# New per-engine orders of work, finer waits, another layout of x in memory, and a moved product in a Mamba, RWKV and mixture-of-experts layer

## The edit

1. On all four computing engines the order of calls in the Mamba phase is another, and in the body the steps beside the units stand at other places. The MoE units themselves are the same.
2. Linked groups (statistics, the taps of the convolution, routing, reciprocal square roots, numerator and denominator, the decay of the state) are split in single instructions that stand in the lists by themselves. Each waits for a semaphore of its own in place of the wait right behind the instruction ahead of it. Some semaphores of the Mamba phase are counted on in the body.
3. `x` lies in memory as sequence, partition, tile, feature, so that one partition's row is one piece of 2 KB where it was four of 512 bytes. The host rearranges it, as it does the other inputs.
4. The receptance `(e_r + 1)` is multiplied with the reciprocal, in PSUM, where it was multiplied with the numerator in SBUF; a product of numerator and reciprocal follows as before.

```diff
+            def tap(s, b, back):
+                before = (TAPS - 2) * (CONV_BLOCKS // 2 * s + b // 2)
+                if back == 1:
+                    dve.wait_ge(tap0_done, CONV_BLOCKS * s + b + 1)
+                else:
+                    dve.wait_ge(tapped[b % 2], before + back - 1)
...
-            statistics(0)
             copy_wq()
             turn_q(0)
             turn_q(1)
+            statistics(0)
+            moments(0)
             statistics(1)
+            epsilons(0)
+            moments(1)
             turn_q(2)
+            rms_norm_first()
+            epsilons(1)
+            residuals(0)
             statistics(2)
-            rms_norm_first()
+            turn_q(3)
+            moments(2)
+            tap(0, 0, 1)
+            tap(0, 0, 2)
+            tap(0, 0, 3)
+            tap(0, 1, 1)
...
-                xr = io["x"].rearrange("s (c p) d -> s p c d", p=P)
...
-                    act.dma_start(x[:, TPS * s:TPS * (s + 1), :], xr[s]).then_inc(x_in[s], 16)
+                    act.dma_start(x[:, TPS * s:TPS * (s + 1), :], io["x"][s]).then_inc(x_in[s], 16)
...
+            def scale_recip(s):
+                dve.wait_ge(er_ready, at_start["er_ready"] + s + 1)
+                dve.wait_ge(recip_ready, 2 * (s + 1))
+                nc.vector.scalar_tensor_tensor(recip[:, :], e_r[:], 1.0, recip[:, :], ALU.add, ALU.mult).then_inc(scaled, 1)
+
             def attend(s):
                 dve.wait_ge(num_ready, s + 1)
-                dve.wait_ge(er_ready, s + 1)
-                link(nc.vector.scalar_tensor_tensor(num[:], e_r[:], 1.0, num[:], ALU.add, ALU.mult))
-                dve.wait_ge(recip_ready, 2 * (s + 1))
+                dve.wait_ge(scaled, scaled_0 + s + 1)
                 nc.vector.tensor_tensor(att[:], num[:], recip[:], ALU.mult).then_inc(att_ready, 1)
...
+                elif here == (20, 0):
+                    route_weigh(2, 1)
+                    sample("a", 1)
+                elif here == (20, 1):
+                    moments("a", 1)
+                    route_total(2, 2)
+                    route_total(2, 3)
+                elif here == (20, 2):
+                    route_weigh(2, 2)
+                    epsilon("a", 1)
+                elif here == (21, 0):
+                    epsilon_a(1)
+                elif here == (21, 1):
+                    divide(0, 0)
+                    divide(0, 1)
+                elif here == (21, 2):
+                    scale_recip(0)
+                    attend(0)
...
-        "x": a[A + "x"],
+        "x": a[A + "x"].reshape(SEQS, TPS, P, P).transpose(0, 2, 1, 3),
```

More of the change, by code:

```diff
@@ L422, in _ @@
             weigh_x(1)
+            weigh_x(2)
+            weigh_x(3)
+            gate_w_out(1)
+            gating(0)
+            decay_x(0)
             skip_x(2)
-            decay_x(0)
+            gating(1)
             decay_x(1)
-            gating(0)
             decay_x(2)
+            rms_g(0)
+            rms_g(1)
+            decay_x(3)
+            rsqrt_var(3)
+            add_skip(2)
+            decay_x(4)
+            decay_x(5)
+            weigh_x(4)
+            gating(2)
@@ L574, in turn_q @@
                                         ALU.mult).then_inc(q_roped, 1)
-            def taps(s, b):
+            def tap(s, b, back):
                 t0, t1 = SEQ * s, SEQ * (s + 1)
[L578 to L586, removed]
+                before = (TAPS - 2) * (CONV_BLOCKS // 2 * s + b // 2)
[3 more added lines that the diff above has]
+                    dve.wait_ge(tapped[b % 2], before + back - 1)
+                ins = nc.vector.scalar_tensor_tensor(
+                    xbc[:, b, t0 + back:t1], conv_ps[b % 2][:, 0:SEQ - back],
+                    col(core, "conv_w", TAPS * b + TAPS - 1 - back), xbc[:, b, t0 + back:t1],
+                    ALU.mult, ALU.add)
+                if back < TAPS - 1:
+                    ins.then_inc(tapped[b % 2], 1)
+                else:
+                    ins.then_inc(conv_done, 1)
             def add_dt_bias():
@@ L728, in _ @@
-            taps(1, 0)
+            turn_q(3)
[4 more added lines that the diff above has]
+            tap(0, 1, 1)
+            epsilons(2)
+            tap(0, 1, 2)
+            tap(0, 1, 3)
+            turn_q(4)
+            tap(0, 2, 1)
+            tap(0, 2, 2)
+            tap(0, 2, 3)
+            tap(0, 3, 1)
+            statistics(3)
+            tap(0, 3, 2)
+            tap(0, 3, 3)
+            tap(1, 0, 1)
+            moments(3)
@@ L729, in _ @@
+            tap(1, 0, 2)
+            tap(1, 0, 3)
+            epsilons(3)
+            tap(1, 1, 1)
+            tap(1, 1, 2)
+            tap(1, 1, 3)
+            tap(1, 2, 1)
+            tap(1, 2, 2)
+            tap(1, 2, 3)
             residuals(1)
-            taps(1, 1)
-            taps(1, 2)
-            taps(1, 3)
+            tap(1, 3, 1)
+            tap(1, 3, 2)
+            tap(1, 3, 3)
             add_dt_bias()
-            taps(2, 0)
+            tap(2, 0, 1)
+            tap(2, 0, 2)
@@ L749, in _ @@
+            tap(2, 2, 2)
+            tap(2, 2, 3)
+            joining(0)
+            mixing(1)
+            tap(2, 3, 1)
+            tap(2, 3, 2)
+            tap(2, 3, 3)
+            weigh_decay()
+            tap(3, 0, 1)
             joining(1)
+            residuals(2)
             mixing(2)
+            tap(3, 0, 2)
+            tap(3, 0, 3)
+            closing(0)
             new_state(0)
-            taps(3, 1)
+            tap(3, 1, 1)
+            new_state(1)
             carried_early(2)
-            new_state(1)
@@ L1289, in _ @@
             warm_up(4)
+            keep_warm(0)
             centre_wq()
@@ L1413, in _ @@
             within(9)
-            project_out(6)
+            turn_g(7)
             add_state(9)
+            products(10)
+            turn_tok(14)
             carry(10)
-            products(10)
-            turn_g(7)
-            seg_sums(10)
+            add_state(10)
+            carry(11)
+            turn_tok(15)
             project_out(7)
+            seg_sums(11)
+            seg_sums(12)
+            products(11)
+            within(10)
             turn_g(8)
-            turn_tok(14)
@@ L1423, in _ @@
[L1423 to L1424 removed]
+            add_state(11)
+            seg_sums(13)
+            products(12)
             project_out(8)
[L1426 to L1436 removed]
+            seg_sums(14)
+            seg_sums(15)
             within(11)
@@ L1438, in _ @@
             products(13)
+            turn_g(9)
+            carry(12)
+            add_state(12)
+            carry(13)
             turn_first()
-            seg_sums(14)
-            add_state(12)
-            seg_sums(15)
+            project_out(9)
+            add_state(13)
+            within(12)
+            within(13)
+            products(14)
+            products(15)
             turn_g(10)
-            carry(13)
-            products(14)
-            add_state(13)
             turn_g(11)
-            within(12)
+            carry(14)
@@ L1872, in beside @@
-                for q in range(7):
-                    if here == ((4, 1), (15, 1), (24, 2), (34, 0), (43, 1), (51, 1), (61, 1))[q]:
-                        turn_x(q + 1)
+                if here == (0, 0):
+                    logits(0)
+                elif here == (4, 1):
+                    turn_x(1)
+                elif here == (5, 2):
+                    logits(1)
+                elif here == (14, 2):
+                    turn_h(0)
+                elif here == (15, 0):
+                    turn_x(2)
+                elif here == (15, 2):
+                    key(0)
+                elif here == (17, 2):
+                    logits(2)
+                elif here == (18, 1):
+                    value(0)
+                elif here == (19, 0):
+                    receptance(0)
+                elif here == (22, 1):
+                    output(0)
+                elif here == (24, 0):
+                    turn_h(1)
+                elif here == (25, 0):
+                    turn_x(3)
+                    key(1)
+                elif here == (25, 1):
+                    turn_c(0)
+                elif here == (26, 1):
+                    logits(3)
+                elif here == (27, 1):
+                    value(1)
+                    receptance(1)
+                elif here == (28, 1):
+                    hidden(0, 0)
+                    hidden(0, 1)
+                    hidden(0, 2)
+                    hidden(0, 3)
+                elif here == (29, 1):
+                    gate_c(0)
+                elif here == (30, 0):
+                    values(0, (0, 1))
+                    values(0, (2, 3))
+                elif here == (30, 1):
+                    output(1)
+                elif here == (32, 0):
+                    turn_h(2)
+                elif here == (34, 0):
+                    turn_x(4)
+                    key(2)
+                elif here == (35, 0):
+                    turn_c(1)
```

(266 more changed lines are left out.)

1566 lines of the change are left out of this document (978 added, 588 removed).

## The computation

```python
x = x + attn_a(_layernorm(x))    # Mamba: q = rope(x @ W_in), rmsnorm, projections, conv of 4 taps,
                                 # state-space scan, gated rmsnorm, W_out, + q
x = x + ffn(_layernorm(x))       # MoE: 8 experts (the top 2 weighted), and a shared branch
x = x + attn_b(_layernorm(x))    # RWKV: time mix with a scan, channel mix
x = x + ffn(_layernorm(x))
# in attn_b
def step(carry, kv_t):
    aa, bb, pp = carry
    kt, vt = kv_t
    ww = u + kt
    p = jnp.maximum(pp, ww)
    e1 = jnp.exp(pp - p)
    e2 = jnp.exp(ww - p)
    y = (e1 * aa + e2 * vt) / (e1 * bb + e2)
...
rwkv = jnp.einsum('btc,oc->bto', sr * att, Wo)     # sr = sigmoid(receptance)
# in ffn
for e in range(E):
    hid = jax.nn.silu(x @ w_gate[e]) * (x @ w_up[e])
    y = y + w_per_expert[:, e:e + 1] * (hid @ w_down[e])
shared = jax.nn.silu(x @ ws_gate) * (x @ ws_up) @ ws_down
```

## Baseline

| what | value |
|---|---|
| time, median of 3 runs | 471.5 us (469.52 to 472.48) |
| span of the profiled execution | 469.2 us |
| TensorE (PE) busy | 439.5 us (94%) |
| VectorE (DVE) busy | 396.6 us (85%) |
| ScalarE (ACT) busy | 343.0 us (73%) |
| GpSimd (POOL) busy | 344.1 us (73%) |
| granted TensorE clock, mean | 0.996 |
| chain that ended last | PE 68%, DVE 11%, issue 7%, ACT 6%, POOL 3%, DMA 2% |
| load of x, 4 transfers of 256 KB | 9.7 us from issue to landing, median |

### One profiled run, no edit

The page is one execution under the profiler, slowest core; times in us unless marked ns, Lnnn a source line. Parts: engine busy times, 40 slices in busy tenths (PEclk is TensorE's granted clock), DMA queues, the critical chain, the costliest instruction groups (busy, mean ns, idle before and its releaser), DMA issues.

```text
span 469.2 us, 10398 instructions
## 1 busy us (share of the span) xinstructions
PE 439.5 (94%) x3624; PEld 299.3 (64%) x3624; DVE 396.6 (85%) x1064; ACT 343.0 (73%) x655; POOL 344.1 (73%) x409
## 2 busy tenths in 40 slices
PE   4997999999899999978999998999999999999996
PEld 4754668788466666545646765576658665766664
DVE  2999899686898888899899989999989867478665
ACT  1698886755989787865798478967995776668552
POOL 2754478999665798689868996799979774477552
PEclk9998999999999999999999999999999999999999
DMA  7300101000310000000000000000000000000000
GB/s 231 116 2 28 41 0 36 2 2 6 116 54 2 2 1 1 1 2 1 1 2 1 0 2 2 1 1 1 1 18 9 1 1 22 2 1 2 24 2 22
DMA packets 7635, 8.98 MB, mean 19 GB/s; under 512 B 800, under 2 KB 5408, under 8 KB 7584
## 3 DMA queue, kind: packets, MB, share of 16 engines
q1 hardware_dynamic: 5328, 7.24, 5.0%
q10 hardware_dynamic: 2256, 1.08, 0.8%
HBM read 7.27 MB, written 1.05 MB: 18 GB/s over the span
## 4 chain that ended last, share of the span: by engine, by line
PE 68%; DVE 11%; issue 7%; ACT 6%; POOL 3%; DMA 2%; SPq 1%; DVEq 0%; POOLq 0%; ACTq 0%
PE bank L1678 11%; PE bank L1679 11%; PE bank L1682 11%; PE bank L1705 6%; PE bank L1707 6%; PE bank L1706 6%; PE bank L1835 3%; DVE x L2139 2%; DMA moe_raw<-in_moe 2%; PE bank L1221 2%; DVE b_hid L2113 2%; PE bank L1712 1%; PE bank L1253 1%; PE bank L1755 1%; ACT b_silu L1893 1%
## 5 line engine op out<-in xcount | busy, mean ns | idle before, releaser
L2411 POOL TENSOR_TENSOR b_hid_lo<-b_hid,b_hid_hi 128x512 f16<-128x512 f32 x143 | 171.3, 1210 | 47.4 <-ACT b_hid_hi L1900 45.4
L1893 ACT ACTIVATE b_silu<-bank 128x512 f32<-128x512 f32 x144 | 85.8, 597 | 47.4 <-PE bank L1682 46.8
L2113 DVE SCALAR_TENSOR_TENSOR b_hid<-bank,b_silu 128x512 f32<-128x512 f32 x144 | 97.4, 685 | 27.2 <-ACT b_silu L1893 18.2
L1678 PE MATMUL bank<-x_hi,wsplit 128*128 128x512 f16 x284 | 107.7, 379 | 3.2 <-DVE b_hid L2113 2.9
L1682 PE MATMUL bank<-x_lo,wsplit 128*128 128x512 f16 x284 | 107.6, 379 | 0.0
L1679 PE MATMUL bank<-x_hi,wsplit 128*128 128x512 f16 x284 | 107.6, 379 | 0.0
L1705 PE MATMUL bank<-wsplit,b_hid_hi 128*128 128x128 f16 x576 | 100.1, 219 | 4.7 <-DVE x L2139 4.5
L1900 ACT CAST b_hid_hi<-b_hid 128x512 f16<-128x512 f32 x144 | 88.1, 612 | 19.3 <-DVE b_hid L2113 18.3
L1707 PE MATMUL bank<-wsplit,b_hid_lo 128*128 128x128 f16 x576 | 100.1, 219 | 0.0
L1706 PE MATMUL bank<-wsplit,b_hid_hi 128*128 128x128 f16 x576 | 100.1, 219 | 0.0
L2139 DVE SCALAR_TENSOR_TENSOR x<-bank,b_w_branch,x 128x128 f32<-128x128 f32 x256 | 71.5, 340 | 8.0 <-PE bank L1707 7.7
(11 more groups left out here) (278 smaller groups left out, 880.7 us busy)
## 6 DMA issues: line engine op xcount, KB each, us to landing
moe_raw<-in_moe SPq DMA_DIRECT2D x9, 384.0 KB, 3.3
x<-in_x ACTq DMA_DIRECT2D x4, 256.0 KB, 9.7
normT<-in_xT SPq DMA_DIRECT2D x4, 256.0 KB, 6.4
out<-x SPq DMA_DIRECT2D x3, 256.0 KB, 2.3
wzx<-in_wzx SPq DMA_DIRECT2D x1, 386.0 KB, 8.7
b_w_rkvo<-in_w_rkvo SPq DMA_DIRECT2D x1, 256.0 KB, 3.0
b_w_fk<-in_w_fk SPq DMA_DIRECT2D x1, 256.0 KB, 2.9
b_w_fv<-in_w_fv SPq DMA_DIRECT2D x1, 256.0 KB, 4.0
```

Of the source, the lines that this page charges most:

```text
L1678: nc.tensor.matmul(dst, hi, x_hi[:, q % 2, :], start=True, stop=False)
L1893: nc.scalar.activation(silu[:, 2 * (u % 2) + blk, :], gate_ps[blk][:, :], ACT.Silu, scale=GU_UNSCALE).then_inc(silu_ready, 1)
L2113: nc.vector.scalar_tensor_tensor(hid[:, 2 * (u % 2) + blk, :], up_ps[blk][:, :], GU_UNSCALE * H_SCALE, silu[:, 2 * (u % 2) + blk, :], ALU. ...
L2411: nc.gpsimd.tensor_tensor(hid_lo[:, slot, :], hid[:, 2 * (u % 2) + blk, :], hid_hi[:, slot, :], ALU.subtract).then_inc(lo_ready, 1)
```

## A guess before measuring

The prediction took TensorE to bound most of the span, with VectorE setting the pace at the start and in 200 to 320 us. Sum: 471.5 - 4 (front) - 3.5 to 4 (body) = about 464 us, range 456 to 471.

## Timing with the edit

Run time went up by 1.5%.

The kernel after takes 478.1 us (475.8 to 478.4), the kernel before 471.2 us beside it: a ratio of 1.0153, with a 95% interval of 1.0114 to 1.0193. It is 7 us slower, where 464 us were forecast. Two disturbed executions, one of 909.7 us of the kernel with the new Mamba phase and the old body (the only one of that kernel that has a trace) and one of 569.5 us of the kernel before, are left out of the ratios.

What follows compares the result with a forecast made beforehand.

Steps and rivals of the forecast that it cites:

- The Mamba phase was put at 4 us faster: Front of the kernel: earlier projection of q, x landing sooner in 2 KB pieces and small waits closed, together 4 us.
- Its first step: Kernel start: VectorE copies the centred weights before the statistics, so the projection of q begins 2 to 3 us sooner.
- the whole stage behind it: Mamba phase from 20 us, VectorE busy 9.75 of 10 us, bound by its taps: shifts with the earlier start.
- The body was to win 3 to 4 us: Body, mainly 200 to 320 us, where VectorE sets the pace: 3 to 4 us back of TensorE's 8.4 us idle.
- The product of receptance and reciprocal in PSUM: Body: moved from SBUF (1.39 us) to PSUM (0.69), saves about 0.7 us for each of four sequences.
- routing and statistics in single steps: Body: these can go to where VectorE has slack; part of the 3 to 4 us, no size of its own.
- The rival in the prediction: Some eight RWKV and routing groups: early steps stall one microsecond each, gains gone, 476 us; slower by over 1%: chance 0.10.

## Afterwards

### Why the prediction was wrong

**The main cause.** The new order puts more of VectorE's steps that read only SBUF at times when GpSimd works on large tiles in SBUF. Such a VectorE instruction mostly stands still until GpSimd's is through: four residual steps of the Mamba phase that took 1.13 us together beside a GpSimd idle but for 0.16 us took 2.55 us beside a busy one. VectorE executes the same 1064 instructions and is busy 407.2 us, where it was busy 396.6, and it sets the pace over most of the stretch from 200 to 360 us (busy for 114 of 120 us from 240 us on). Of the loss of 7 us, 5.6 us come from the new body: with the old Mamba phase and the new body the kernel took 475.7 us against 470.2. When GpSimd's large subtraction was replaced by memsets that only write, in both bodies alike, the new body cost nothing over the old one (471.6 us against 472.2, each beside a kernel before of about 470). VectorE's busy time fell by 16.5 us in the new body and by 5.6 in the old one. So for the body it is shown that the loss goes with these meetings. That the new order has no cost of its own besides is less sure, as the memsets keep GpSimd busy 30 us longer, which could hide one; but without them VectorE's waits were no longer in the new body than in the old.

**The Mamba phase was put at 4 us faster and is 1.8 us slower.** Run alone in front of the old body, it took 472.4 us against 470.2. Its first step was right: with VectorE's copy ahead of the statistics, the projection of q began at 6.26 us and not 8.75, the 2 to 3 us of the estimate, and VectorE began to split the cumulative rows of the state space at 45.3 us and not 48.9. The step that failed is that the whole stage behind it, busy on VectorE, shifts with it. The lead was gone at the first MoE product (118.83 us against 117.95). In the trace three things can eat it. The residuals `q` take 7.9 us and not 4.5, again beside GpSimd. The decay weights of the state (`wdec`) stand in VectorE's list behind three taps of the convolution more, at 56.93 us where they were at 55.50, so that GpSimd, which had started ahead, waits 2.2 us for them. And TensorE's granted clock fell to 1.2 GHz from 13.2 to 16.6 us, right after TensorE had been busy for 0.84 of 3 us; in the kernel before it was busy for all of these 3 us and kept 2.4 GHz. With the new Mamba phase in front of the old body, at the same mean granted clock (0.993 to 0.994), the loss is 1.0 us and not 1.8 (472.35 against 471.33). So some 0.8 us, an estimate from these medians, goes with the clock. How the rest divides was not tried.

**The body was to win 3 to 4 us and lost 5.6.** The product of receptance and reciprocal in PSUM was sized rightly: 0.69 us and not 1.38, and alone it makes the kernel 1.3 us faster (a ratio of 0.9972). The step that failed is that routing and statistics in single steps can go where VectorE has slack, at the length that they had. A step has no fixed length here: a subtraction of the routing (`b_shift`, 128x32) took 0.19 us in the median and up to 1.2 us beside GpSimd, a layer norm (`b_norm`) 0.34 us in the mean before and 0.81 after. Over the whole kernel VectorE's idle time did fall, by 3.5 us; whether by the finer order, or because longer instructions fill what were waits, is not shown. The longer instructions took back three times that.

**The rival in the prediction had nearly the time (476 us) but not the mechanism.** It let steps stand ahead of their inputs and hold the unit work behind them. VectorE's waits did not grow: all its idle time went from 72.6 to 69.1 us, and the waits of its MoE product from 27.2 to 27.8 us. It was held inside its instructions, where the profile counts it as busy. That the number came near is luck, and its sum does not give it either: eight stalls of one microsecond with the gains gone make 471.5 + 8 = 479.5 us.

**The sign was there to be read.** The prediction priced the product with the receptance at 1.39 us in SBUF, and one with an operand in PSUM, on the same 128x512 elements, at 0.69. It took the difference as a matter of where the operand lies. It was GpSimd running beside it: all four of these products had GpSimd busy through them. With memsets in place of the subtractions, the same product in SBUF took 0.67 to 0.69 us in three sequences, beside a memset, and 1.55 us in the fourth, beside a multiplication of GpSimd. With that read as contention, moving a dozen kinds of steps to new places beside a GpSimd that is busy 50 of 60 us becomes a risk with a price, and a chance of 0.10 for slower was too low.

The Trainium skill, page "SBUF — State Buffer", section "Who interferes with whom", states that a VectorE instruction with two SBUF inputs contends with a GpSimd instruction that reads SBUF and not with one that only writes. The runs agree: with memsets for GpSimd's subtractions, a mix of two SBUF inputs (`b_mixed`) went from 1.152 to 0.778 us and `b_shift` from 0.453 to 0.187. The same section of the Trainium skill states that a tensor-scalar can enter a two-port mode and contend in it, and that the engine that comes second is then blocked for the whole instruction. The tensor-scalar `b_norm` agrees in part: it kept 0.661 of its 0.809 us with the memsets, and one beside memsets alone took 0.95 us; but beside GpSimd's power on 128x4 elements (1.01 us) it took its undisturbed 0.35 us, though it ran wholly inside that instruction.

### What to carry to other kernels

Before steps of VectorE are moved, look at its groups for one form that has two lengths, and at what GpSimd runs beside the long ones. If the instructions read SBUF alone and GpSimd works on large SBUF tiles beside the long ones, a place in the list has a price that waits do not show; price a new order with it, or put one operand in PSUM where a bank allows. And when busy time grows at the same count of instructions, compare mean lengths by form before looking at waits. When an engine is started earlier, look also at whether its next inputs come earlier: TensorE's early start here only made a gap behind it, and the granted clock fell after the gap.

### What the runs showed of the hardware

- The smallest instructions pay most, in proportion. An addition on 128x4 elements (`b_ln_veps`) takes 0.17 us undisturbed and averages 0.746 us in the kernel after (0.519 before), as three of its four stand still until a GpSimd subtraction of 1.16 us is through.
- Writes of GpSimd are not harmless to all. The tensor-scalar `b_v_eps` (128x4, SBUF to SBUF; 0.17 us undisturbed) took 0.57 us beside memsets alone, and its mean in the new body went up with the memsets, from 0.661 to 1.131 us, while two-input instructions got faster. The two longest of its four (2.28 and 1.51 us) began beside a two-input instruction of GpSimd and ended with the memsets behind it.
- Not each long GpSimd instruction holds VectorE. Its power on 128x4 elements takes 1.01 us. In the new body with the old Mamba phase, two mixes of SBUF inputs on 128x512 elements (`b_shared_h`, at 178.39 and 223.96 us) began and ended inside such a power; they took 0.75 us each, near the shortest of their kind, and the powers kept their 1.01 us.
- GpSimd's subtraction kept its median of 1.16 us in both kernels; mostly VectorE was the one that stood still. GpSimd too can be it: beside the product in SBUF of the kernel before at 209.68 us, a multiplication of GpSimd that takes 1.09 us elsewhere took 1.54.
